# A top-32 attention kernel: flagged groups of tiles are recounted, and only short tiles are searched

## The chip, the cores and the metric

The kernel runs on one core of one Trainium2 chip. The time is the device time of one execution, in microseconds (us); the figure compared is the median of several runs. Five engines work beside each other and meet at semaphores: PE (TensorE, matrix multiplication), DVE (VectorE, elementwise work and searching), ACT (ScalarE, activations and copies), POOL (GpSimd) and SP (SyncE, which issues DMAs). An engine's *queue* or *sequencer* runs the instructions that do no arithmetic on tiles: waits, drains, branches, register loads; they are marked DVEq, ACTq and so on.

## The reference, cut to what matters

The model is a deformable convolution, two layers of top-k self-attention with a top-k feed-forward, and a mixture of experts. Only the attention concerns us. `x` has shape (8, 3136, 64), with 8 heads of 8 channels, so 64 pairs of image and head, and there are two layers:

```python
q, kk, v = (proj(wq), proj(wk), proj(wv))
scale = jnp.asarray(1.0 / np.sqrt(Hd), x.dtype)
scores = jnp.einsum('bhqd,bhkd->bhqk', q, kk) * scale
vals, idx = jax.lax.top_k(scores, k)          # k = 32 of 3136
w = jax.nn.softmax(vals, axis=-1)
vg = jnp.take_along_axis(v[:, :, None, :, :], idx[..., None], axis=3)
out = jnp.einsum('bhqk,bhqkd->bhqd', w, vg)
```

Each of the 3136 rows of scores keeps its 32 largest values, and the rest count for nothing.

## The kernel before

`heads` loops over the 64 pairs of image and head in eight iterations of eight (`attend`), once in each layer. A head's scores are 25 tiles of 128 rows (the last has 64) by 3136 columns in fp32. So there are 2 x 64 x 25 = 3200 tiles in all. The work on a tile runs through the engines like this:

- PE makes the scores (`scores`, L289) and ACT copies them to `S`, a ring of 8 tiles (`keep`, L421). ACT may overwrite a slot only when the check of the group of the tile that held it is done (`s_free`).
- DVE cuts each row into 32 chunks of 98 columns and takes the 8 largest of each with MAX8 (`part_top`, L510). They go to `C` ordered by rank: first the largest of every chunk, then the second of every chunk, up to the eighth.
- `candidates` (interleaved with the `part_top` of the next tile) makes a row's list: the first three ranks, 96 values, and the 8 largest of the ranks four to eight, which `lower` (L529) puts into the 8 places ahead of them. Three rounds of MAX8 (L537) and MATCH_REPLACE8 (L538) on these 104 values, and one last MAX8 (L542), give the 32 largest, `M8`. The 32nd is the row's threshold.
- The mask `Z` (1 where a score is below the threshold) is made by POOL (L232) or ACT (L430), in a fixed order of makers.
- `doubt` (L546) marks a row where the list may have lost something: the largest eighth value of any chunk, or the eighth value of `lower`, is still above the threshold after the rounds. The rounds overwrite places of the list that they have taken.
- PE adds the marks of a group up (`flag`), DVE brings the sums of a group to `FI` (`collect`), and `check` reads them. There are six groups a head (`CHECKS`): five of four tiles and one of five, so 768 checks in all. A check comes three tiles after its group's last one, at chunk 24, in DVE's own order of work. When the group has a mark, DVE waits for the group's masks, and loads each tile's count into a register (`value_load`, L572), tests it (L573) and runs `search` on a marked tile: three times MATCH_REPLACE8 and MAX8 over the full 3136 columns, and then a new mask.
- The `part_top` at that place releases the group (`s_free`). PE then uses the masks (`fill`, L327 and L336, in the order `shifted`, `masked`), ACT takes exponentials (L451), and PE forms the weighted sums (`values`, L372).

What follows the check on DVE is the next chunks of the current tile; who waits for it is ACT's `keep` (it needs `s_free`), PE's `fill`, and through them everything else.

Of the kernel before, what the change touches and what calls it, by code (L numbers as in the profile page):

```python
# [4 lines left out]
F32 = mybir.dt.float32  # L5
BF16 = mybir.dt.bfloat16
FP8 = mybir.dt.float8e4
U8 = mybir.dt.uint8
I32 = mybir.dt.int32
ALU = mybir.AluOpType  # L10
ACT = mybir.ActivationFunctionType
AX = mybir.AxisListType

BATCH, CH, HGT, WID = 8, 64, 56, 56
TOK = HGT * WID
# [6 lines left out]
NT = -(-TOK // 128)  # L22
TOKP = NT * 128
TOPK = 32
CHUNKS = 32
# [3 lines left out]
def tile_rows(t):  # L29

    return min(128, TOK - 128 * (t % NT))
# [27 lines left out]

CHUNK = TOK // CHUNKS  # L60
TIERS = 3
TOP_AT = 8
LOW_AT = TOP_AT + TIERS * CHUNKS
RANKED = TOP_AT + 8 * CHUNKS
RING = 8
MASKS = 10
MAKERS = "PAPPAPPPAP"
# [41 lines left out]
def piece_of(k):  # L109

    end = CHUNK * (k + 1)
    return next(c for c in range(AP) if CW * sum(PIECES[:c + 1]) >= end)


def attend(nc, m, base, n):
# [4 lines left out]
    with semaphores(nc, *names) as sems, nc.Block() as block:  # L120
# [39 lines left out]
        def side(i):  # L160
            return i % 2

        def slot(t):
            return t % RING

        def maker(tile):
            return MAKERS[tile % MASKS]

        def mask_at(tile):
            x = tile % MASKS  # L170
            k = sum((MAKERS[y] == "A") == (MAKERS[x] == "A") for y in range(x))
            return (m.ZA if MAKERS[x] == "A" else m.Z)[:, k, :]
# [11 lines left out]
        def mask_freed(tile):  # L184

            i, t = divmod(tile - MASKS, NT)
            if (i, t // 4) not in sets:
                return 0
            return first_unit[set_index(i, t // 4) + 1]
# [305 lines left out]
        @block.vector  # L495
        def _(dve):
            count = [0]

            def chained(op):

                if count[0]:
                    dve.wait_ge(step, count[0])
                count[0] += 1
                op().then_inc(step, 1)

            def part_top(tile, k, checked=False):
                rows = tile_rows(tile % NT)
                if k == 0 or piece_of(k) > piece_of(k - 1):
                    dve.wait_ge(a_ev, AP * tile + piece_of(k) + 1)
                ins = dve.max(m.C[0:rows, tile % 2, TOP_AT + k:RANKED:CHUNKS],  # L510
                              m.S[0:rows, slot(tile), CHUNK * k:CHUNK * k + CHUNK])
                if k == CHUNKS - 1:
                    ins.then_inc(tops, 1)
                if checked:
                    ins.then_inc(s_free, 1)

            def candidates(tile):

                i, t = divmod(tile, NT)
                rows = tile_rows(t)  # L520
                C = m.C[0:rows, tile % 2, :]
                few = C[:, 0:LOW_AT]

                def top(r):
                    return m.M8[0:rows, side(i), t, 8 * r:8 * r + 8]

                def lower():
                    dve.wait_ge(tops, tile + 1)
                    return dve.max(C[:, 0:8], C[:, LOW_AT:RANKED])  # L529

                def last():
                    return dve.tensor_reduce(m.C8[0:rows, t:t + 1], C[:, RANKED - CHUNKS:RANKED], AX.X, ALU.max)

                steps = [lambda: chained(lower), lambda: chained(last)]
                for r in range(4):
                    if r < 3:
                        steps.append(lambda r=r: chained(lambda: dve.max(top(r), few)))  # L537
                        steps.append(lambda r=r: chained(lambda: dve.match_replace(few, top(r), few, LOW)))  # L538

                def final():  # L540
                    dve.wait_ge(step, count[0])
                    dve.max(top(3), few).then_inc(found, 1)  # L542

                def doubt():
                    dve.wait_ge(found, tile + 1)
                    dve.tensor_scalar(m.VI[0:rows, t:t + 1], m.C8[0:rows, t:t + 1], C[:, 7:8],  # L546
                                      m.M8[0:rows, side(i), t, 31:32], ALU.max, ALU.is_gt).then_inc(viol, 1)

                def mask():
                    if mask_freed(tile):  # L550
                        dve.wait_ge(e_mm, mask_freed(tile))
                    dve.tensor_scalar(mask_at(tile)[0:rows, :], m.S[0:rows, slot(tile), :],
                                      m.M8[0:rows, side(i), t, 31:32], None, ALU.is_lt, saturate=False).then_inc(z_dve, 1)
                return steps + [final, doubt] + ([mask] if maker(tile) == "D" else [])

            def collect(i, g):

                done = len(CHECKS) * i + g + 1
                at = slice(CHECKS[g][0], CHECKS[g][-1] + 1)
                dve.wait_ge(flag_mm, done)  # L560
                dve.tensor_copy(m.FI[32:33, at], flags[:, at]).then_inc(flag_in, 1)
                dve.tensor_reduce(m.FI[32:33, 31:32], flags[:, at], AX.X, ALU.max).then_inc(flag_in, 1)

            def check(i, g):

                checked = CHECKS[g]
                dve.wait_ge(flag_in, 2 * (len(CHECKS) * i + g + 1))
                flagged = nc.vector.value_load(m.FI[32:33, 31:32], min_val=0, max_val=128)
                with nc.vector.If(flagged > 0):
                    masks_made(dve, NT * i + checked[-1])  # L570
                    for t in checked:
                        n_t = nc.vector.value_load(m.FI[32:33, t:t + 1], min_val=0, max_val=128)  # L572
                        with nc.vector.If(n_t > 0):  # L573
                            search(i, t)

            def search(i, t):
                rows = tile_rows(t)
                S = m.S[0:rows, slot(NT * i + t), :]
                M8 = m.M8[0:rows, side(i), t, :]
                dve.drain()  # L580

                for r in range(1, 4):
                    dve.match_replace(S, M8[:, 8 * r - 8:8 * r], S, LOW)
                    dve.drain()
                    dve.max(M8[:, 8 * r:8 * r + 8], S)
                    dve.drain()
                Z = mask_at(NT * i + t)[0:rows, :]
                dve.tensor_scalar(Z, S, M8[:, 31:32], None, ALU.is_lt, saturate=False)
                dve.drain()
                dve.scalar_tensor_tensor(Z, S, LOW, Z, ALU.is_gt, ALU.mult, saturate=False)  # L590
                dve.drain()

            for tile in range(TILES):
                steps = candidates(tile - 1) if tile else []
                for k in range(CHUNKS):
                    checked = False
                    for g in range(len(CHECKS)):
                        before = tile - LATE - CHECKS[g][-1]
                        if k == 14 and before >= 0 and before % NT == 0:
                            collect(before // NT, g)  # L600
                        if k == 24 and before >= 0 and before % NT == 0:
                            check(before // NT, g)
                            checked = True
                    part_top(tile, k, checked)
                    if k % 2 == 1 and steps:
                        steps.pop(0)()
                for remaining in steps:
                    remaining()
            if n:
                for remaining in candidates(TILES - 1):  # L610
                    remaining()
                collect(n - 1, len(CHECKS) - 1)
                check(n - 1, len(CHECKS) - 1)
                dve.drain().then_inc(s_free, 1)
# [14 lines left out]
def attend_memory(nc, ctx, m):  # L629
    for name, shape, dt in (  # L630
            ("Q", [128, 2, TOK], BF16), ("K", [128, 2, TOK], BF16), ("V9", [128, NT * (HD + 1)], F32),
            ("V1", [128, 2, NT, 32], F32), ("S", [128, RING, TOK], F32), ("Z", [128, MASKS - MAKERS.count("A"), TOK], FP8), ("ZA", [128, MAKERS.count("A"), TOK], BF16),
            ("W", [128, 4, 2, QW], F32), ("O4", [128, QW], F32), ("OS", [HD + 1, 2, QW], F32),
            ("C", [128, 2, RANKED], F32), ("C8", [128, NT], F32), ("M8", [128, 2, NT, 32], F32),
            ("VI", [128, NT], F32), ("FI", [33, 32], I32), ("P", [128, 2, 3, 4], BF16), ("R", [128, 2, 4], F32),
            ("NEG", [128, 128], BF16), ("identb", [128, 128], BF16)):
        m[name] = ctx.enter_context(nc.sbuf_tensor(name, shape, dt))

# [1605 lines left out]
```

## Time and profile before

| | |
|---|---|
| median of 3 runs | 31025.67 us (30994.74 to 31053.72) |
| the profiled execution | 31029.18 us |
| its span, first to last instruction | 31027.1 us |
| DVE busy | 27113.2 us, 87% of the span |
| PE busy | 25435.5 us, 82% |
| ACT busy | 23763.4 us, 77% |
| POOL busy | 19632.6 us, 63% |
| mean granted TensorE clock | 0.906 |

The profile is one execution, and the median of the runs is 3.5 us below it. Busy times are unions of an engine's instructions; waits, drains, branches and register loads are not counted as busy, so an engine that stands still behind them is idle with the note "issue".

### The profile page before, as it was taken

The numbers are of one execution on the slowest core, as the hardware profiler recorded it, in microseconds if no ns is written. First come the engines' busy times: TensorE is split into PE (matmuls) and PEld (weight loads), VectorE is DVE, ScalarE is ACT, GpSimd is POOL, SyncE is SP. The second block draws the span as 40 slices with busy tenths as digits, with TensorE's granted clock in tenths as the row PEclk, the third lists the DMA queues.
The fourth block names the chain that finished last, engine by engine and source line by source line (L and its number), as shares of the span: only waits on it lengthen the run. The fifth ranks groups of instructions, "written<-read, shape, count | busy, mean of one in ns | idle before, by whom it ended". The sixth has DMA issues, their size and how long they took to land. (4 is left out here: it accounts for less than half of the span.)

```text
span 31027.1 us, 621399 instructions
## 1 busy us (share of the span) xinstructions
PE 25435.5 (82%) x191144; PEld 11618.2 (37%) x191145; DVE 27113.2 (87%) x155048; ACT 23763.4 (77%) x28857; POOL 19632.6 (63%) x7792
## 2 busy tenths in 40 slices
PE   7968877788888888888857888788888887888868
PEld 5743333333333333333323333333333333333322
DVE  6769899998989898989868989898999898999975
ACT  2238887788888888988827989798888887898833
POOL 0027776677777767777706777677777776777710
PEclk8989998899999989999968999899999898999979
DMA  1010000000000000000010000000000000000011
GB/s 47 13 66 6 6 5 6 5 6 5 6 6 6 6 5 6 6 6 6 5 62 23 6 6 6 6 6 5 6 6 6 5 6 5 6 6 6 5 39 58
DMA packets 125487, 383.03 MB, mean 12 GB/s; under 512 B 24964, under 2 KB 83220, under 8 KB 110040
## 3 DMA queue, kind: packets, MB, share of 16 engines
q1 hardware_dynamic: 118968, 324.00, 3.2%
q8 instruction: 1550, 25.40, 0.4%
q14 instruction: 2537, 20.78, 0.2%
q10 hardware_dynamic: 2432, 12.85, 0.1%
HBM read 207.77 MB, written 129.00 MB: 11 GB/s over the span
## 5 line engine op out<-in xcount | busy, mean ns | idle before, releaser
L232 POOL TENSOR_SCALAR Z<-S,M 128x3136 uint8<-128x3136 f32 (+1 forms) x2240 | 18390.0, 8215 | 6158.8 <-PE banks L336 5796.4
L510 DVE MAX8 C<-S 128x8 f32<-128x98 f32 x102400 | 19758.1, 252 | 1931.8 <-ACT S L421 1788.7
L421 ACT COPY S<-banks 128x896 f32<-128x896 f32 (+1 forms) x12800 | 10266.9, 820 | 1936.2 <-DVE C L510 673.0
L451 ACT ACTIVATE W<-banks 128x1024 f32<-128x1024 f32 (+1 forms) x9524 | 9796.2, 1029 | 1716.2 <-PE banks L336 1650.5
L327 PE MATMUL banks<-Q,K 99*128 99x512 bf16 (+2 forms) x22550 | 6433.5, 370 | 2667.2 <-ACT S L421 1407.7
L289 PE MATMUL banks<-K,Q 96*128 96x448 bf16 x22400 | 6577.1, 371 | 1457.6 <-ACT W L451 554.4
L372 PE MATMUL banks<-W,V 128*32 128x512 f32 (+1 forms) x45100 | 6840.7, 586 | 108.9 <-ACT W L454 78.9
L336 PE MATMUL banks<-NEG,Z 128*128 128x128 bf16 (+1 forms) x56300 | 6027.2, 224 | 0.0
L336 PEld LDWEIGHTS banks<-NEG,Z 128*128 128x128 fp8e4 x56300 | 4596.7, 101 | 1765.5 <-issue 263.2
L336 PE MATMUL banks<-NEG,ZA 128*128 128x128 bf16 (+1 forms) x24150 | 4782.3, 223 | 0.0
L327 PEld LDWEIGHTS banks<-Q,K 99*128 99x128 bf16 (+1 forms) x22550 | 1635.5, 99 | 7457.9 <-ACT S L421 3618.0
L289 PEld LDWEIGHTS banks<-K,Q 96*128 96x128 bf16 x22400 | 1627.0, 100 | 4085.8 <-ACT S L421 2049.3
L430 ACT ACTIVATE ZA<-S,M 128x3136 bf16<-128x3136 f32 (+1 forms) x960 | 2809.3, 2926 | 2.9 <-DVE M L542 2.9
L336 PEld LDWEIGHTS banks<-NEG,ZA 128*128 128x128 bf16 (+1 forms) x24150 | 2332.5, 101 | 715.9 <-issue 84.8
L537 DVE MAX8 M<-C 128x8 f32<-128x104 f32 x9600 | 2402.9, 250 | 1.6
L538 DVE MATCH_REPLACE8 C<-M,C 128x104 f32<-128x104 f32 x9600 | 2402.5, 250 | 0.0
L372 PEld LDWEIGHTS banks<-W,V 128*32 128x32 f32 x45100 | 1128.2, 111 | 1985.8 <-issue 1688.1
L892 POOL MEMSET dc_tap<- 128x5600 f32 x14 | 66.7, 4768 | 1463.4 <-PE banks L913 1318.0
L529 DVE MAX8 C<-C 128x8 f32<-128x160 f32 (+1 forms) x3200 | 986.6, 308 | 1.6
L950 ACT ACTIVATE dc_d<-banks,c_omb 128x224 f32<-128x224 f32 x378 | 169.1, 448 | 1031.9 <-PE banks L902 1030.4
L924 PE MATMUL banks<-dc_g,c_wcv 128*128 128x224 f32 x2800 | 781.5, 361 | 104.1 <-DVE dc_g L1013 104.1
L382 PE MATMUL banks<-O,c_fold 128*9 128x512 f32 (+1 forms) x1804 | 835.6, 545 | 36.6 <-ACT O L462 34.7
(219 smaller groups left out, 17005.0 us busy)
## 6 DMA issues: line engine op xcount, KB each, us to landing
K<-k_parts SPq DMA_DIRECT2D x130, 147.0 KB
Q<-q_parts SPq DMA_DIRECT2D x130, 147.0 KB
q_parts<-pj_parts SPq DMA_DIRECT2D x24, 784.0 KB, 4.7
k_parts<-pj_parts SPq DMA_DIRECT2D x24, 784.0 KB, 7.7
V<-v_rows SPq DMA_DIRECT2D x130, 112.5 KB, 7.5
v_rows<-pj_vt SPq DMA_DIRECT2D x8, 1800.0 KB, 11.8
att<-OS SPq DMA_DIRECT2D x772, 18.0 KB
K<-k_parts SPq DMA_DIRECT2D x130, 98.0 KB
```

The source lines that it names most:

```text
L232: pool.tensor_scalar(mask_at(tile)[0:rows, :].bitcast(U8), m.S[0:rows, slot(tile), :], m.M8[0:rows, side(i), t, 31:32], None, ALU.is_lt).t ...
L289: mm = pe.matmul(bank[pair(score_at[a]) + j][0:rows, 0:CW], m.Q[0:ZERO_TO, side(i), 128 * t:128 * t + rows], m.K[0:ZERO_TO, side(i), at:at ...
L327: pe.matmul(bank[b + x // per][0:rows, at:at + w], m.K[0:MAX_AT + 3, side(i), 128 * k:128 * k + rows], m.Q[0:MAX_AT + 3, side(i), QW * g:Q ...
L336: mm = pe.matmul(bank[b + x // per][0:rows, at:at + cols], mask_at(NT * i + t)[:, 128 * k:128 * k + rows], m.NEG[:, 0:cols], start=False, ...
L372: mm = pe.matmul(psO[32 * (k % 4):32 * (k % 4) + 32, 0:w], m.V1[0:rows, side(i), k, :], m.W[0:rows, at, x // per, w * (x % per):w * (x % p ...
L421: act.copy(m.S[0:rows, slot(tile), at:at + CW * w].rearrange("p (a n) -> p a n", a=w), m.AB[0:rows, pair(score_at[a]):pair(score_at[a]) + ...
L430: act.activation(mask_at(tile)[0:rows, :], m.S[0:rows, slot(tile), :], ACT.Relu, bias=m.M8[0:rows, side(i), t, 31:32], scale=-1.0).then_in ...
L451: ins = act.activation(m.W[:, e % 4, 0:n_banks, :], m.AB[:, b:b + n_banks, :], ACT.Exp)
L510: ins = dve.max(m.C[0:rows, tile % 2, TOP_AT + k:RANKED:CHUNKS], m.S[0:rows, slot(tile), CHUNK * k:CHUNK * k + CHUNK])
L529: return dve.max(C[:, 0:8], C[:, LOW_AT:RANKED])
L537: steps.append(lambda r=r: chained(lambda: dve.max(top(r), few)))
L538: steps.append(lambda r=r: chained(lambda: dve.match_replace(few, top(r), few, LOW)))
```

## The change

Two things are changed, and both are in DVE's program. First, the layout of `C`: the 96 values of the first three ranks come first, the 8 values of `lower` come behind them, and the list of the rounds is the 96 and the first seven of `lower`, 103 values. The eighth value of `lower` stays out of the rounds, and `doubt` compares it, as it is, with the threshold.

Second, a flagged group is recounted. For each of its tiles DVE runs one `tensor_scalar` over the 3136 columns, which writes the mask again and adds up, per row, how many scores are below the threshold. Six small instructions turn the counts into one flag for each tile and each block of 32 partitions. Then each tile's four flags are loaded into registers and added, and `search` runs only where a row has more than 32 scores at or above its threshold.

```diff
-TOP_AT = 8
-LOW_AT = TOP_AT + TIERS * CHUNKS
-RANKED = TOP_AT + 8 * CHUNKS
+LOW_AT = TIERS * CHUNKS
+FEW = LOW_AT + 7
+RANKED = 8 * CHUNKS
...
-                ins = dve.max(m.C[0:rows, tile % 2, TOP_AT + k:RANKED:CHUNKS],
+                ins = dve.max(m.C[0:rows, tile % 2, k:RANKED:CHUNKS],
...
-                few = C[:, 0:LOW_AT]
+                few = C[:, 0:FEW]
...
-                    return dve.max(C[:, 0:8], C[:, LOW_AT:RANKED])
+                    return dve.max(C[:, LOW_AT:LOW_AT + 8], C[:, LOW_AT:RANKED])
...
-                    dve.tensor_scalar(m.VI[0:rows, t:t + 1], m.C8[0:rows, t:t + 1], C[:, 7:8],
+                    dve.tensor_scalar(m.VI[0:rows, t:t + 1], m.C8[0:rows, t:t + 1], C[:, FEW:FEW + 1],
...
-                    for t in checked:
-                        n_t = nc.vector.value_load(m.FI[32:33, t:t + 1], min_val=0, max_val=128)
-                        with nc.vector.If(n_t > 0):
+                    recount(i, checked)
+                    for x, t in enumerate(checked):
+                        short = [nc.vector.value_load(m.CI[32 * q:32 * q + 1, x:x + 1], min_val=0, max_val=1)
+                                 for q in range(4)]
+                        with nc.vector.If(short[0] + short[1] + short[2] + short[3] > 0):
                             search(i, t)
+
+            def recount(i, checked):
+                dve.memset(m.CN[:, :], float(TOK))
+                dve.drain()
+                for x, t in enumerate(checked):
+                    rows = tile_rows(t)
+                    dve.tensor_scalar(mask_at(NT * i + t)[0:rows, :], m.S[0:rows, slot(NT * i + t), :],
+                                      m.M8[0:rows, side(i), t, 31:32], 0.0, ALU.is_lt, ALU.add,
+                                      accum_out=m.CN[0:rows, x:x + 1], saturate=False)
+                dve.drain()
+                dve.tensor_scalar(m.CT[:, :], m.CN[:, :], TOK - TOPK - 0.5, None, ALU.is_lt)
+                dve.drain()
+                dve.transpose(m.CN[:, :], m.CT[:, :])
+                dve.drain()
+                dve.tensor_reduce(m.CT[:, 0:1], m.CN[:, :], AX.X, ALU.max)
+                dve.drain()
+                dve.transpose(m.CN[:, :], m.CT[:, :])
+                dve.drain()
+                dve.tensor_copy(m.CI[:, :], m.CN[:, 0:8])
+                dve.drain()
```

Three small tiles, `CN`, `CT` and `CI`, are added to the memory.

## Rows read from the trace of the kernel before

**Rows 1.** Windows over the attention of the two layers: busy us (instructions) by engine.

```profile
core 0: us, PE busy (x) PEld busy (x) DVE busy (x) ACT busy (x) POOL busy (x), PEclk, DMA share, GB/s
2100.00:15500.00 13400.00, 11207.06 (x88178) 4910.22 (x88178) 12201.07 (x73046) 11290.55 (x13424) 9763.21 (x3878) 0.92 0.02 6
17000.00:29700.00 12700.00, 10663.59 (x84461) 4677.46 (x84461) 11550.61 (x69694) 10795.29 (x12837) 9299.96 (x3705) 0.92 0.02 6
```

**Rows 2.** The same for two iterations of eight heads, first check to first check.

```profile
18064.72:19644.05 1579.33, 1388.64 (x11015) 608.29 (x11014) 1444.11 (x9097) 1410.07 (x1679) 1216.69 (x484) 0.94 0.02 6
24632.18:26411.15 1778.97, 1401.80 (x11011) 615.34 (x11010) 1624.05 (x9174) 1411.73 (x1679) 1216.60 (x484) 0.89 0.02 5
```

**Rows 3.** The same two windows, DVE's L590 (once in each search) alone.

```profile
18064.72:19644.05 1579.33, 0.00 (x0) 0.94 0.02 6
24632.18:26411.15 1778.97, 23.98 (x7) 0.89 0.02 5
```

**Rows 4.** DVE's groups in the iteration without a search: count, busy, mean ns, idle before.

```profile
L510 DVE MAX8 C<-S 128x8 f32<-128x98 f32 (+1 forms) x6401 | 1235.9, 252 | 126.3 <-ACT S L421 122.2
L537 DVE MAX8 M<-C 128x8 f32<-128x104 f32 (+1 forms) x600 | 150.1, 250 | 0.1
```

**Rows 5.** Timeline of DVE around one flagged check: start, us, instruction, idle before it.

```profile
2667.39 0.74 DVE L510 MAX8 C<-S 128x8 f32<-128x98 f32 x4
2670.49 0.09 DVE L583 MATCH_VALUE_LOAD S<-M,S 128x8 f32 x1 [2.36 <-issue]
2670.57 3.41 DVE L583 MATCH_REPLACE8 S<-M,S 128x3136 f32<-128x3136 f32 x1
...
2693.62 3.42 DVE L590 SCALAR_TENSOR_TENSOR ZA<-S,ZA 128x3136 bf16<-128x3136 f32 x1
2697.94 0.76 DVE L510 MAX8 C<-S 128x8 f32<-128x98 f32 x4 [0.89 <-issue]
```

**Rows 6.** Timeline of ACT at the same check.

```profile
2674.45 1.02 ACT L451 ACTIVATE W<-banks 128x1024 f32<-128x1024 f32 x1
2698.28 0.91 ACT L421 COPY S<-banks 128x896 f32<-128x896 f32 x1 [22.81 <-DVE C L510]
```

**Rows 7.** DVE's groups by shape over the whole span: the search.

```profile
L585 DVE MAX8 M<-S 128x8 f32<-128x3136 f32 x138 | 473.0, 3428 | 11.1 <-issue 0.9
...
L588 DVE TENSOR_SCALAR Z<-S,M 128x3136 fp8e4<-128x3136 f32 x32 | 59.3, 1853 | 3.4 <-issue 1.0
```

**Rows 8.** Line 583 alone: ns min/median/max, then what ended DVE's idle before it.

```profile
L583 DVE MATCH_VALUE_LOAD S<-M,S x138: 92/92/93, 2670.5 to 29415.1; 128x8 f32 x138
...
  issue: 117.7, 40
  POOL Z L232: 28.3, 7
  ACT ZA L430: 16.9, 5
```

**Rows 9.** DVE's L510 by shape over the whole span: the idle time before it.

```profile
L510 DVE MAX8 C<-S 128x8 f32<-128x98 f32 x98304 | 18991.8, 253 | 1931.8 <-ACT S L421 1788.7 <-issue 77.7
```

**Rows 10.** DVE's sequencer, lines 572 and 573: ns min/median/max.

```profile
L572 DVEq TENSOR_LOAD <-FI x188: 296/301/484, 2667.8 to 29429.6; - x188
L572 DVEq FUSED_REGOPS  x188: 183/183/183, 2668.2 to 29429.9; - x188
L572 DVEq SEQ_ASSERT  x188: 23/23/33, 2668.4 to 29430.2; - x188
...
L573 DVEq COMPARE_BRANCH  x188: 43/56/74, 2668.4 to 29430.2; - x188
```

**Rows 11.** Small DVE operations by shape over the whole span.

```profile
L532 DVE TENSOR_REDUCE C<-C 128x1 f32<-128x32 f32 x3072 | 514.2, 167 | 0.0
...
L529 DVE MAX8 C<-C 128x8 f32<-128x160 f32 x3072 | 947.7, 308 | 0.0
```

More of the change, by code:

```diff
@@ L634, in attend_memory @@
             ("C", [128, 2, RANKED], F32), ("C8", [128, NT], F32), ("M8", [128, 2, NT, 32], F32),
-            ("VI", [128, NT], F32), ("FI", [33, 32], I32), ("P", [128, 2, 3, 4], BF16), ("R", [128, 2, 4], F32),
+            ("VI", [128, NT], F32), ("FI", [33, 32], I32), ("CN", [128, 32], F32), ("CT", [128, 32], F32), ("CI", [128, 8], I32), ("P", [128, 2, 3, 4], BF16), ("R", [128, 2, 4], F32),
             ("NEG", [128, 128], BF16), ("identb", [128, 128], BF16)):
```

## The prediction, made before the changed kernel ran

> **What bounds the kernel now.** I read the windows first. The attention of the two layers takes 26,100 us of the 31,027 us span, and DVE is busy there for 91% of the time, PE for 84%, ACT for 85% [rows 1]. Then I compared two iterations of eight heads. One has no search and takes 1579.33 us; one has seven and takes 1778.97 us [rows 2, 3]. PE, ACT and POOL are busy equally long in both, so the 199.6 us are time in which they wait: 28.5 us per search. Without a search the cadence is 1579.33 / 200 = 7.9 us a tile, with DVE busy for 7.2 us, and its idle time is ended by ACT's copies [rows 2, 4]. So in quiet heads DVE, ACT and PE hold each other up, and at a flagged check DVE alone sets the time.
>
> One such check shows how. DVE has its last MAX8 at 2667.39, searches from 2670.49 to 2697.04, which is 26.55 us, and resumes at 2697.94 [rows 5]. ACT has 7 us of other work, then waits 22.81 us for the slot that the check releases [rows 6]. A stall of DVE longer than those 7 us stops the whole chain, and the granted clock is 0.94 in the quiet iteration and 0.89 in the other [rows 2], so the cover is mostly given back. I therefore take the loss as the stall less a constant. The stall is on average 26.55 us of search, 1.0 us of waiting for masks (28.3 + 16.9 us over 46 searches), and (117.7 + 77.7) / 46 = 4.2 us of "issue" [rows 8, 9], 31.8 us together; 28.5 us reach the span, so the constant is 3.3 us.
>
> **How often.** The 138 rounds of L583 are 46 searches, and the 188 register loads are the tiles of the flagged groups [rows 8, 10]. What the change does to these depends on the data, so I computed the scores from the reference's inputs and applied both rules to every row. The old rule marks 47 rows, in 46 tiles of 45 groups, 37 of four tiles and 8 of five: 188 tiles, as in the trace. The new rule adds one row, in a group of its own: 46 groups, 192 tiles. All but that row are marked by a chunk whose eighth value is above the threshold, and such a chunk rarely holds a ninth. Only 7 tiles in flagged groups have a row with more than 32 scores at or above its threshold. So 39 of 46 searches go, and 46 recounts come.
>
> **The change part by part.**
>
> *Searches*: 39 x 26.55 = -1035 us, all from a stretch where nothing covers them.
>
> *Count instructions*: 192 over 3136 columns. None in the trace accumulates. The nearest rows are the same operation without the sum, 1.85 us, and MAX8, a search over a row of the same width, 3.43 us [rows 7]. I take 3.43, since a running sum over a row is nearer to MAX8, which also carries a result along the row: 192 x 3.43 = +659 us. The ends are 192 x 1.85 = 355 and, with a read-out of the sum as long as a 160-column MAX8 (0.31 us [rows 11]), 718 us. The Trainium skill (VectorE: DVE Perf Modes, section "The perf-mode tier table") lists an fp32 tensor_scalar at two elements a cycle and tensor_reduce at one, and does not list the form that does both; by the first entry the term would be 355 us, by the second 659 us.
>
> *Register loads*: this part speaks against the change. The old code makes one load per tile of a flagged group; its "issue" idle, jump and entry included, is 195.4 / 188 = 1.04 us a tile [rows 8 to 10]. The new code makes four. A further load costs its 0.301 + 0.183 + 0.023 us [rows 10] and, as I estimate from the 0.89 us between search and MAX8 [rows 5], of which 0.56 us are the four instructions, some 0.03 us between instructions: 0.60 us. Three additions at about the price of a branch, 0.05 us, come to 0.15. So a tile costs 1.04 + 1.80 + 0.15 = 2.99 us, and 192 tiles 574 us, against 195: +379 us. DVE stands still behind a drain, so nothing hides this. Ends: if a further load costs only its 0.301 us, +179 us; if it costs the full 1.04 us, +603 us.
>
> *The tail of the recount*: five small operations at 0.17 us (nearest row: TENSOR_REDUCE of 32 columns [rows 11]), a shorter memset, and seven drains of 0.08 us, the gap between two operations of the search (of its 26.55 us, 3 x (0.09 + 3.41 + 3.43) + 1.85 + 3.42 = 26.06 us are work [rows 5, 7], and the rest is seven gaps). That is 1.5 us a group, +69 us in all; between 40 and 100 us.
>
> *One more flagged group*: 1.0 us of masks less the constant 3.3 us, -2 us.
>
> *Always on the path*: the seven operations of the rounds read 103 columns, not 104. From 104 to 160 columns MAX8 grows from 250 to 308 ns [rows 4, 11], about 1 ns a column, so 7 x 3200 x 1 ns = 22 us of DVE busy time. In quiet heads DVE waits for ACT anyway (122.2 us in 200 tiles [rows 4]), so I take -4 us, between 0 and -22. The new places in `C` change no instruction's shape; I price them at nothing.
>
> *Waits*: no semaphore is added or moved. Behind the recount on DVE are the rest of the tile's chunks; behind it on other engines is what waits now, ACT's copies and PE's masks. A flagged group without a search would stall DVE for 1.0 + 4 x 3.43 + 1.5 + 4 x 2.99 = 28.2 us, where a searched one stalls it for 31.8 us now: the stall gets hardly shorter, and stays far above the 7 us that the ring covers.
>
> Sum: -1035 + 659 + 379 + 69 - 2 - 4 = +66 us. On the profiled execution (31,029.18 us) that gives 31,095; on the median, 3.5 us lower, 31,092. I predict 31,092 us.
>
> **The rivals.**
>
> *The count runs at two columns a cycle.* For: the plain form does so on the same tiles [rows 7]. Against: it has a sum to carry. The count term is 355 us, and the time 31,092 - 304 = 30,788 us, faster.
>
> *The further loads cost only their TENSOR_LOAD.* For: the rest may run beside the next load. Against: in the row for a single load the parts add up without overlap. 31,092 - 200 = 30,892 us, faster.
>
> *The larger skipped block stalls every check.* 722 of the 768 checks jump over the block, which grows from some 100 to some 160 instructions. A jump over one search costs up to 0.89 - 0.56 = 0.33 us when DVE is empty [rows 5, 10]; at the check, queued MAX8s cover it, and the idle "issue" before L510, 77.7 us in all, is accounted for by the returns from 45 flagged groups [rows 9]. If a jump outlasts the queued work by 0.33 us, 722 x 0.33 = +238 us: 31,330 us, slower. It decides from the point where the jump takes longer than the MAX8s queued ahead (about four, 0.74 us [rows 5]). The Trainium skill (Runtime: NRT & Kernel Launch, section "Instruction fetch mechanics") says that a taken branch whose target is outside the two fetched pages waits for the fetch; that would be this rival, and no row of the trace shows it at a check.
>
> *The recount frees no tile.* If its counts came out short for every marked tile, 39 searches stay: 31,092 + 1,035 = 32,127 us.
>
> **How the numbers follow.** The forecast has 0.74, two columns 0.15, cheap loads 0.05, the skipped block 0.04, no tile freed 0.02. The forecast's own range is 30,980 to 31,200, mostly from the loads (a third of the way to either end) and the count's read-out. The range for 8 in 10 reaches down to the two-column case: 30,780 to 31,200. A measurement of this kernel tells about 0.2%, 62 us, from no change; the forecast lies at that edge, so its chance splits into 0.40 slower, 0.32 same and 0.02 faster. With the rivals: faster 0.22, same 0.32, slower 0.46.
>
> **What would show it.** The changed profile should have 21 rounds of MATCH_REPLACE8 over 3136 columns instead of 138; 192 TENSOR_SCALARs with a sum, at 3.43 us (1.85 us would be the first rival); 768 loads in flagged groups, with some 0.6 us from one to the next; and an unflagged check without idle time on DVE. A quiet iteration should still take about 1579 us; if it changes by over 4 us, the part that I call always on the path is wrong. If the 46 stalls average far from 29 us, a term above is mis-sized.

## The result, and the profile after

| | before | after |
|---|---|---|
| median | 31031.1 us (4 runs) | 31405.81 us (31400.53 to 31418.29, 4 runs) |
| ratio | | 1.0122, 95% interval 1.0105 to 1.014 |
| span of the profiled execution | 31027.1 us | 31416.5 us |
| DVE busy | 27113.2 us | 26752.1 us |
| mean granted clock | 0.906 | 0.901 |

The changed kernel is 1.2% slower: the medians lie 375 us apart, and by the interval of the ratio the difference is 326 to 434 us. The forecast of 31,092 us had the right sign but only 66 us of it, and the measured time lies above the range. DVE does 361 us less work, and yet the span grows by 389 us. So idle time of DVE has been added, and its groups say where. Here are DVE's groups of the changed kernel by shape over the whole span (count, busy us, mean ns, idle us before them and what ended it):

```profile
L510 DVE MAX8 C<-S 128x8 f32<-128x98 f32 x98304 | 18969.9, 253 | 2731.2 <-issue 1394.6 <-ACT S L421 1278.0
L583 DVE TENSOR_SCALAR_CACHE_REDUCE Z<-S,M 128x3136 fp8e4<-128x3136 f32 x132 | 454.4, 3476 | 3.6
...
L607 DVE MAX8 M<-S 128x8 f32<-128x3136 f32 x21 | 72.0, 3427 | 1.6
L605 DVE MATCH_REPLACE8 S<-M,S 128x3136 f32<-128x3136 f32 x21 | 71.6, 3409 | 0.0
...
L583 DVE DVE_READ_ACCUMULATOR Z<-S,M 128x1 f32 x132 | 10.9, 83 | 0.0
...
L579 DVE MEMSET CN<- 128x32 f32 x46 | 3.9, 85 | 79.6 <-POOL Z L232 66.3 <-ACT ZA L430 13.0 <-issue 0.3
```

The first row is the one to read. Before the chunks' MAX8s DVE now stands still for 1394.6 us with the note "issue", that is, waiting for nothing that the profile shows. It was 77.7 us [rows 9]. The wait for ACT's copies fell from 1788.7 to 1278.0 us in the same row: part of the new idle time takes the place of the old.

The searches went as forecast: 21 rounds in L605 and L607, which is 7 searches, where there were 138 rounds [rows 7, 8]. The flagged groups are 46, by the count of the MEMSET.

This is a flagged group without a search, in DVE's timeline (start us, us, instruction, idle before it), to be laid next to [rows 5]:

```profile
2668.96 0.09 DVE L579 MEMSET CN<- 128x32 f32 x1
2669.16 3.48 DVE L583 TENSOR_SCALAR_CACHE_REDUCE Z<-S,M 128x3136 fp8e4<-128x3136 f32 x1
2672.57 0.09 DVE L583 DVE_READ_ACCUMULATOR Z<-S,M 128x1 f32 x1
2672.57 3.48 DVE L583 TENSOR_SCALAR_CACHE_REDUCE Z<-S,M 128x3136 fp8e4<-128x3136 f32 x1
...
2683.74 0.21 DVE L593 STREAM_TRANSPOSE CN<-CT 128x32 f32<-128x32 f32 x1
2684.02 0.17 DVE L595 CAST CI<-CN 128x8 int32<-128x8 f32 x1
2697.45 1.73 DVE L510 MAX8 C<-S 128x8 f32<-128x98 f32 x10 [13.25 <-issue]
```

From 2668.96 to 2697.45 are 28.5 us without a search. Before, the same check took 29.8 us with one, from the end of the last MAX8 (2667.39 + 0.74) to 2697.94 [rows 5]. The sixteen loads and four tests, with the way back to the chunks, are the 13.25 us at the end: 3.31 us a tile.

And here is what the prediction priced at nothing, a check that is **not** flagged. This is DVE at the fifth check of an iteration in which nothing is flagged, first in the kernel before, then after:

```profile
18187.23 0.26 DVE L546 TENSOR_SCALAR VI<-C,M 128x1 f32<-128x1 f32 x1
18187.40 1.35 DVE L510 MAX8 C<-S 128x8 f32<-128x98 f32 x7
```

```profile
18432.65 0.25 DVE L546 TENSOR_SCALAR VI<-C,M 128x1 f32<-128x1 f32 x1
18432.82 0.74 DVE L510 MAX8 C<-S 128x8 f32<-128x98 f32 x4
18436.16 1.08 DVE L510 MAX8 C<-S 128x8 f32<-128x98 f32 x6 [2.60 <-issue]
```

Four MAX8s that were issued ahead of the branch run, and then DVE is empty for 2.60 us before the first MAX8 behind the skipped block. I counted these over the trace: a chunk's MAX8 that waits for no semaphore, and starts more than 0.2 us after DVE's previous instruction, within 6 us of the load of an unflagged check. Before, no unflagged check of 723 has such idle time; after, 362 of 722 have it, 805 us in all. Of the 96 places of a check in the program (48 in each layer), 46 have it every time, 36 never, and 14 once or twice, for some 0.3 us. The iteration that [rows 2] shows without a search takes 1594.62 us in place of 1579.33, with PE, ACT and POOL busy for about as long as before. In it 23 checks have such idle time, 53 us, so that the 15.3 us which reach the span are 0.29 of it. The window over it (columns as there):

```profile
18311.78:19906.40 1594.62, 1394.97 (x11013) 611.90 (x11010) 1440.66 (x9097) 1410.22 (x1678) 1216.55 (x484) 0.94 0.02 6
```

### The profile page after: what moved, and what is told of

Same layout as the page of the kernel before. It is cut to its first block and busy times, and to the rows that moved or that the text cites. A ratio compares the mean times of both kernels' runs of the same rounds, so it can differ in the third digit from the quotient of the medians.

```text
span 31416.5 us, 623538 instructions
## 1 busy us (share of the span) xinstructions
PE 25509.5 (81%) x191144; PEld 11651.7 (37%) x191145; DVE 26752.1 (85%) x155279; ACT 23769.5 (76%) x28857; POOL 19630.5 (62%) x7792
## 5 line engine op out<-in xcount | busy, mean ns | idle before, releaser
L510 DVE MAX8 C<-S 128x8 f32<-128x98 f32 x102400 | 19736.6, 252 | 2731.2 <-issue 1394.6
L538 DVE MATCH_REPLACE8 C<-M,C 128x103 f32<-128x103 f32 x9600 | 2396.1, 250 | 0.0
L537 DVE MAX8 M<-C 128x8 f32<-128x103 f32 x9600 | 2393.9, 249 | 1.6
```

Of the source, the lines that this page charges most:

```text
L510: ins = dve.max(m.C[0:rows, tile % 2, k:RANKED:CHUNKS], m.S[0:rows, slot(tile), CHUNK * k:CHUNK * k + CHUNK])
```

## The experiments

Three theories stood at the start of the experiments. JUMP: jumping over the longer block costs time at unflagged checks. LAYOUT: the new order of `C` and the 103 columns cost it. WORK: the recount and the loads in flagged groups cost all of it. The *block* is the code behind a check's test, which DVE jumps over when nothing is flagged. Its length is given in instructions of DVE, waits, drains and loads included, for a group of four tiles, with the group of five in brackets: 101 (126) before, 162 (199) after. *Idle time at unflagged checks* is counted as above.

### e1_pad: the kernel before with a longer block

```diff
                         with nc.vector.If(n_t > 0):
                             search(i, t)
+                    with nc.vector.If(flagged > 127):
+                        for _ in range(59 if len(checked) == 4 else 71):
+                            dve.memset(m.PD[:, :], 0.0)
```

> The kernel before, with 59 memsets (71 in the group of five tiles) added at the end of each check's block, inside a test that is never true, so that the block that an unflagged check jumps over is as long as in the changed kernel; nothing of them runs. Theory JUMP (the longer block makes the jump itself cost about 2.3 us at part of the checks): some 340 of the 723 unflagged checks leave DVE idle for about 2.3 us with nothing awaited, 780 us together, and the time rises by about 250 us over the kernel before (31,200 to 31,400). Rival LAYOUT (the new order of C and the 103 columns cost it) and rival WORK (the recount and the loads in flagged groups cost it all): the time of the kernel before, within 30 us, and no such idle time.

Measured: 31,170.97 us against 31,016.24 us, ratio 1.0052 (1.0035 to 1.0069), +155 us. Idle time without a cause stands at 261 of 723 unflagged checks, 599 us, where there was none. The chunks' row of this kernel, to be compared with [rows 9]:

```profile
L510 DVE MAX8 C<-S 128x8 f32<-128x98 f32 x98304 | 18970.7, 253 | 2090.3 <-ACT S L421 1330.6 <-issue 697.9
```

"issue" rises by 620 us and the wait for ACT falls by 458 us; the difference, 162 us, is close to the 155 us. Nothing of the padding ran, so the length of a block that is jumped over is enough. That is JUMP in kind, but not in size: 261 checks and not 340, and a time just below the 31,200 to 31,400 us that it gave. On the span about 0.25 of the idle time is left (0.18 to 0.36 by the interval), since DVE would have waited for ACT anyway for much of it.

### e2_layout: the layout and the test of the eighth value alone

```diff
-                    recount(i, checked)
...
+                    for t in checked:
+                        n_t = nc.vector.value_load(m.FI[32:33, t:t + 1], min_val=0, max_val=128)
+                        with nc.vector.If(n_t > 0):
+                            search(i, t)
```

> The changed kernel's layout of C and its test of the eighth lower value, with the check and the search of the kernel before: every marked tile is searched. JUMP and WORK: 47 searches in place of 46, so the kernel before plus 28 us, within 0.2% of it, and no idle time without a cause at unflagged checks. LAYOUT: about 250 us over the kernel before.

Measured: 31,028.77 us against 31,016.24 us, ratio 1.0003 (0.9993 to 1.0013). LAYOUT falls. The rows of its L590 (here L610) show 33 and 14 searches, 47 with the one more that the new rule marks:

```profile
L610 DVE SCALAR_TENSOR_TENSOR Z<-S,Z 128x3136 fp8e4<-128x3136 f32 x33 | 113.0, 3425 | 2.5
...
L610 DVE SCALAR_TENSOR_TENSOR ZA<-S,ZA 128x3136 bf16<-128x3136 f32 x14 | 47.9, 3425 | 1.1
```

### e5_nosearch: the flagged groups' work without long jumps

This kernel leaves out the search; the recount, its loads and its tests stay.

```diff
                         with nc.vector.If(short[0] + short[1] + short[2] + short[3] > 0):
-                            search(i, t)
+                            dve.drain()
```

> The changed kernel with the search left out: the recount, its loads and its tests run, and a short tile keeps the list and the mask it has, so that part of the computation is missing. A block holds some 86 instructions (104 in the group of five), shorter than in the kernel before. Theory JUMP: no idle time without a cause at unflagged checks; what is left is the work of the flagged groups, which the changed kernel's trace puts at 1651 us with 186 us of searches in it, so 1465 us against 1483 us before: the time of the kernel before less some 20 us, about 31,000 us. Rival WORK (the flagged groups cost the whole rise of 378 us, the jumps nothing): the changed kernel less 7 x 28.5 us, 31,205 us.

Measured: 30,986.74 us against 31,010.1 us, ratio 0.9992 (0.9983 to 1.0002), -23 us (-53 to +6), as JUMP expected; WORK expected 31,205 us and falls. Its chunks' row:

```profile
L510 DVE MAX8 C<-S 128x8 f32<-128x98 f32 x98304 | 18983.9, 253 | 2471.3 <-ACT S L421 1788.6 <-issue 620.9
```

At unflagged checks 9 us of idle time are left, so "issue" is here almost wholly the loads and tests of the flagged groups: 612 us, or 3.19 us for each of the 192 tiles. With 7 searches at 28.5 us put back (200 us), the work of the flagged groups makes -23 + 200 = +177 us. What is left of the 375 us, some 200 us, is the jumps' share, known to some 60 us by the intervals of the two ratios. That agrees with e1_pad: 805 us of idle time at 0.25 are 201 us. That the two come so close is luck.

### pad30 and pad150: other lengths of the block

The kernel before with 28 or 148 never-run memsets in each block, as in e1_pad.

> The kernel before with 28 never-run memsets in each block: 131 instructions (156). With no such idle time at 101 (126) instructions and about 2.3 us at 261 of 723 checks at 162 (199), JUMP by length expects a number between, 60 to 200 checks, and 20 to 100 us over the kernel before.

> The kernel before with 148 never-run memsets in each block: 251 instructions (276). JUMP by length expects idle time at most of the 723 checks. If its price is a fixed one a jump, it stays at 2.3 us each, some 1500 us in all and 300 to 450 us on the span; if it grows with the length, it is 3 to 5 us each and more on the span.

Each has one run, beside runs of the kernel before from 30,986 to 31,039 us with a median of 31,010.1 us, so pad30's 40 us are hardly clear of them:

| kernel | block, four (five) tiles | unflagged checks with idle time | us of it | mean us | time over before |
|---|---|---|---|---|---|
| e5_nosearch | 86 (104) | 28 | 9 | 0.3 | |
| before | 101 (126) | 0 | 0 | | |
| pad30 | 131 (156) | 80 | 150 | 1.9 | 40 us |
| e1_pad | 162 (199) | 261 | 599 | 2.3 | 155 us |
| pad150 | 251 (276) | 708 | 1680 | 2.4 | 350 us |

```profile
L510 DVE MAX8 C<-S 128x8 f32<-128x98 f32 x98304 | 18885.9, 252 | 2400.3 <-issue 1836.4 <-ACT S L421 534.2
```

The row is pad150's. The mean price of one jump that stalls goes from 1.9 to 2.4 us and doesn't grow in step with the length; the number of jumps that pay it does, from none at 101 (126) to 708 at 251 (276). Those are all that the count can see: the other 15 are the last checks of an iteration, with no chunk behind them. The share that reaches the span is 350 / 1680 = 0.21: the wait for ACT has shrunk from 1788.7 to 534.2 us.

What DVE waits for can be read from the packets that bring instructions. The profile's page lists them by queue (packets, MB, share of the DMA engines), first for the kernel before, then for pad150:

```profile
q14 instruction: 2537, 20.78, 0.2%
```

```profile
q14 instruction: 3433, 28.12, 0.3%
```

At 150 more instructions in each of 768 blocks there are 896 more packets, one for every 129 instructions added, though the padding never runs. Nearly all packets of this queue are 8 KB, and the trace has the time of each. In the changed kernel the idle time ends 1.2 to 1.55 us after such a packet has landed at 346 of the 362 unflagged checks that have it (797 of the 805 us); in e1_pad at 260 of 261, and in pad150 at all 708. Of all the chunks' MAX8s in the changed kernel only one in 26 starts at that distance from a landing. So the idle time is a wait for instructions; that the packets are DVE's own is inferred from their growing with DVE's code.

### e3_split: two short jumps in place of a long one

```diff
-                        if k == 24 and before >= 0 and before % NT == 0:
-                            check(before // NT, g)
-                            checked = True
+                        if k in (18, 24) and before >= 0 and before % NT == 0:
+                            check(before // NT, g, 0 if k == 18 else 1)
+                            checked = k == 24
```

> The changed kernel with each check's block cut in two behind two tests of the same register: the recount and the first two tiles at chunk 18, the other two or three tiles at chunk 24. The same work runs in flagged groups, and each jump is over some 70 to 105 instructions in place of 160 to 200. JUMP: no idle time without a cause at unflagged checks, and about 250 us less than the changed kernel, 31,150 us; what is left over the kernel before is the work in flagged groups. LAYOUT and WORK: the time of the changed kernel, 31,400 us.

Measured: 31,385.21 us, ratio 1.0119 (1.0102 to 1.0136): nothing is won. JUMP's expectation fails, and the time is the one that LAYOUT and WORK gave; it is the trace that still shows the jumps. By the same count idle time stands at 468 unflagged checks now, 570 us in all, a mean of 1.2 us, all of it behind the second of the two jumps; 467 of these end 1.2 to 1.55 us after the landing of a packet. The first MAX8 behind the first jump waits for a semaphore and so isn't counted; the profile puts 328 us more before it, at 497 checks, down to "issue". The chunks' row shows about as much "issue" as the changed kernel has:

```profile
L510 DVE MAX8 C<-S 128x8 f32<-128x98 f32 x98304 | 18930.1, 253 | 2664.6 <-issue 1451.0 <-ACT S L421 1182.3
```

So the reading "a jump under some 126 instructions is free" is wrong. Two of some 70 to 105 instructions, six chunks apart (0.73 us from branch to branch, by the median), are not free.

### e6_oneload: one load a tile

```diff
-                dve.tensor_copy(m.CI[:, :], m.CN[:, 0:8])
+                for q in range(4):
+                    dve.tensor_copy(m.CQ[0:1, q, :], m.CN[32 * q:32 * q + 1, 0:8])
                 dve.drain()
+                dve.tensor_reduce(m.CI[0:1, :], m.CQ[0:1, :, :].rearrange("p q x -> p x q"), AX.X, ALU.max)
+                dve.drain()
...
+                        short = nc.vector.value_load(m.CI[0:1, x:x + 1], min_val=0, max_val=1)
+                        with nc.vector.If(short > 0):
```

> The changed kernel with one register load a tile in place of four: four copies of 8 columns and one reduction bring the flags of the four blocks of partitions together. The block is some 128 instructions (154). If the loads cost what the changed kernel's trace shows (3.2 us a tile, against 1.04 us before), the flagged groups cost 192 x 2.2 us less and 46 x 1 us more, 380 us less than in the changed kernel, and the shorter jumps cost about half as much, some 100 us less: about 30,920 us. If the loads are cheap and the jumps are not: about 31,250 us.

Measured: 30,804.06 us against 31,010.1 us, ratio 0.9933 (0.9917 to 0.995). It is faster than both kernels. It came out 116 us below what I expected. Its "issue" is 308.5 us, of which 151 us are at 105 unflagged checks, and the other 158 us make 0.82 us a tile. So the jumps' idle time fell by 654 us, a quarter of which is 164 us where I expected some 100, and a load with its test cost 0.22 us less than the 1.04 us that I took, 42 us over 192 tiles. That covers 106 of the 116 us.

```profile
L510 DVE MAX8 C<-S 128x8 f32<-128x98 f32 x98304 | 19011.9, 253 | 2055.5 <-ACT S L421 1674.1 <-issue 308.5
```

### e4_marked, e7_apart and e8_apart_oneload: only marked tiles are recounted

```diff
                     for t in parts[part]:
                         n_t = nc.vector.value_load(m.FI[32:33, t:t + 1], min_val=0, max_val=128)
                         with nc.vector.If(n_t > 0):
+                            recount(i, t)
+                            short = [nc.vector.value_load(m.CI[32 * q:32 * q + 1, 0:1], min_val=0, max_val=1)
+                                     for q in range(4)]
+                            with nc.vector.If(short[0] + short[1] + short[2] + short[3] > 0):
                                 search(i, t)
```

`recount` here counts one tile, and one transpose and one reduction bring its flags together; the check is cut into parts of at most two tiles at chunks 18 and 24 (16, 20 and 24).

> Only a marked tile is recounted (one count, four loads, and a search if it is short); the blocks hold at most two tiles, some 100 instructions, and stand at chunks 18 and 24 (16, 20 and 24 in the group of five). A flagged group without a search should stall DVE for 4 x 1.04 us of loads and tests, 3.6 us of counting, 1 us of small operations, 2.6 us of four loads and 1 us of masks, 12 us in place of 30. JUMP with WORK: 46 x 9 us + 7 x 26.5 us = 600 us in place of 1311 us, so about 30,320 us. LAYOUT: some 250 us more, 30,570 us.

Measured: 30,518.57 us against 31,016.24 us, ratio 0.9844 (0.9828 to 0.9861), 200 us above what I expected of JUMP with WORK. Again there is idle time at 508 of 722 unflagged checks, 643 us, at a mean of 1.27 us; a quarter of that are 160 us. As in e3_split, the count leaves out MAX8s that wait for a semaphore; with those that the profile puts down to "issue" it is 886 us. In e7_apart the parts stand at chunks 16 and 30 (16, 23 and 30).

> The kernel with the recount of marked tiles alone (two blocks of some 100 instructions a check), its blocks moved from chunks 18 and 24 to 16 and 30 (16, 23 and 30 in the group of five), so that the two jumps lie about 3.3 us apart in place of 1.5 us. That kernel left DVE idle without a cause at 508 of 722 unflagged checks, 643 us. SUM (what counts is how many instructions are passed over in a short time, since the program must catch up): fewer than 250 checks, about 250 us, and 100 us less time, 30,420 us. EACH (each jump has its own price, by its length): again some 500 checks and 30,520 us.

Measured: 30,479.61 us against 31,043.46 us, ratio 0.9817 (0.9801 to 0.9833). By the count neither expectation holds as a whole: 595 checks have idle time, as EACH would have it, but 366 us in all, nearer to SUM, with a mean of 0.61 us. The packets take the two kinds of idle time apart. What ends 1.2 to 1.55 us after a landing is found at 82 checks, 68 us, where e4_marked has it at 508 checks, 600 us; for the wait for instructions, SUM holds. The time lies between the two expectations. The other 297 us are gaps of about 0.5 us, and they come with the check's load. In the sequencer's rows it starts 0.04 us after the end of the reduction that writes what it reads, at all 722 unflagged checks; in the kernel before, where ten chunks lie between, it starts 1.24 us after it at 708 of 723. One unflagged check in DVE's timeline shows how little is queued ahead of the load at 13,023.50 (L562 is the reduction):

```profile
13023.31 0.14 DVE L562 TENSOR_REDUCE FI<-banks 1x1 int32<-1x4 f32 x1
13023.49 0.43 DVE L510 MAX8 C<-S 128x8 f32<-128x98 f32 x2
13023.83 0.07 DVE L538 MATCH_VALUE_LOAD C<-M,C 128x8 f32 x1
13023.89 0.25 DVE L538 MATCH_REPLACE8 C<-M,C 128x103 f32<-128x103 f32 x1
13024.66 0.43 DVE L510 MAX8 C<-S 128x8 f32<-128x98 f32 x2 [0.51 <-issue]
```

> The same with one load a marked tile in place of four, the flags of the four blocks of partitions brought together by four copies and a reduction. By the loads' price of 0.6 us each against some 0.2 us a copy: 46 x 1 us less than with the blocks apart alone, about 50 us, 30,370 us under SUM and 30,470 us under EACH.

Measured: 30,422.8 us, ratio 0.9796 (0.978 to 0.9813), the fastest, 57 us under e7_apart. One load in place of four was worth the 50 us that were expected. Idle time stands at 685 unflagged checks, 449 us, most of it (358 us) again the gaps of about 0.5 us. Its counts (L596) are 33 + 14, one a marked tile, where the changed kernel makes 192:

```profile
L596 DVE TENSOR_SCALAR_CACHE_REDUCE Z<-S,M 128x3136 fp8e4<-128x3136 f32 x33 | 114.6, 3474 | 74.1 <-issue 49.9 <-POOL Z L232 16.8 <-ACT ZA L430 7.5
...
L596 DVE TENSOR_SCALAR_CACHE_REDUCE ZA<-S,M 128x3136 bf16<-128x3136 f32 x14 | 48.7, 3476 | 69.1 <-issue 48.1 <-POOL Z L232 15.3 <-ACT ZA L430 5.6
```

## Why the prediction was wrong, point by point

**How often: right.** 46 groups, 192 counts, 768 loads and 21 rounds of search, all as counted from the inputs.

**The searches: right.** They kept their price, and 39 went.

**The count: right.** It ran at the pace of MAX8. The two count rows of the timeline above start 3.41 us apart; with the 3.43 us that I took from MAX8, 192 of them made 659 us, and with the measured distance they make 655. The read-out of the sum (83 ns) lies beside the next count. The rival with two columns a cycle falls: the plain form on the same tiles took 1853 ns [rows 7], the form with the sum 3476. The Trainium skill (VectorE: DVE Perf Modes, section "The perf-mode tier table") has no entry for this form; in this trace it behaves as the table's entry for tensor_reduce.

**The tail: right.** From the end of the last count to the end of the CAST, the five operations and their drains take some 1.3 us, and the MEMSET with its drain 0.2 us, against 1.5.

**The loads: somewhat too low.** I took 2.99 us a tile; e5_nosearch shows 3.19, some 40 us more in all. The parts of a load, in the sequencer's rows of the changed kernel:

```profile
L573 DVEq TENSOR_LOAD <-CI x768: 299/312/537, 2684.3 to 29816.9; - x192
L573 DVEq FUSED_REGOPS  x768: 183/183/203, 2684.6 to 29817.3; - x192
L573 DVEq SEQ_ASSERT  x768: 23/23/33, 2684.8 to 29817.5; - x192
...
L575 DVEq FUSED_REGOPS  x192: 114/114/114, 2687.0 to 29817.5; - x192
```

Four times the first three, none beside another, and the sum of the flags in one FUSED_REGOPS. The rival with cheap loads falls. The median hides two kinds of load: 430 took about 0.30 us, as priced, and 338, the third of every tile and the first of 146 tiles, about 0.53 us. These are some 75 us more than priced, and the other parts came out some 35 us cheaper. Why there are two kinds is open.

**The masks: too low.** The MEMSET waits 79.3 us for masks of POOL and ACT; I had carried over 45.2 us [rows 8]. The flagged groups together therefore rose by some 177 us (e5_nosearch with the searches put back), where the sum said 70: 40 of the 107 us are the loads and 34 the masks. The remaining third isn't settled; it is of the size that the interval of e5_nosearch leaves open.

**Always on the path: right in itself.** e2_layout shows no difference that can be measured. But the test that I gave for it, a quiet iteration within 4 us of 1579, came out at 1594.62 us for another reason.

**The larger skipped block: this is the step that failed.** I set it to zero in the sum, and gave it 0.04 as a rival with 0.33 us a jump. The argument was that 723 jumps over 101 or 126 instructions left no idle time on DVE, and that queued MAX8s cover a jump. That was true of the old length and says nothing of a longer one. The measured price is 2.2 to 2.3 us, seven times mine, at half of the checks; the point from which I said the rival decides, a jump longer than the 0.74 us of queued work, was passed. It gives some 200 us of the 375. Of the idle time only about a quarter reaches the span, which I hadn't allowed for either: I would have put all of it on the path. That my rival's 238 us lie near these 200 us is luck, since the price, the number of jumps and the share were all different.

The Trainium skill (Runtime: NRT & Kernel Launch, section "Instruction fetch mechanics") named the mechanism: a taken branch whose target isn't among the fetched pages waits for the fetch. These runs agree: the stalls come with the length, at the same places of the program, and end 1.2 to 1.55 us after a packet of instructions has landed. They differ from its figure. By its pages of 256 instructions, two of them held, a jump over fewer than 256 would stay within the window once the second page is in, and here 131 to 156 already stall 80 checks and two jumps of 70 to 105 some 468. With the 128 or so instructions of a packet of this queue in place of 256, the same rule fits single jumps: no stall up to 126 instructions, some from about 128 (e6_oneload) on, and one at every check that can be counted at 251 (276). That two packets are held is inferred from these counts.

**Slips of the sums.** Seven gaps in 0.49 us are 0.07 us each, not 0.08, and the loads' lower end is +178 us, not +179; neither matters.

## What to carry to other kernels

Code that an engine jumps over isn't free: before a block behind a rare test grows, compare its length with jumps that the trace shows to be free, and put no price from a shorter jump on a longer one. Work that runs rarely should also be written short: here a recount of marked tiles alone (47 counts in place of 192), with one register load in place of four and in blocks set apart, turned a loss of 1.2% into a gain of 2.0%. Most of that is work that no longer runs, since idle time at unflagged checks fell only from 805 to 449 us. And a stall on an engine that waits for another anyway reaches the span only in part, here 0.21 to 0.29 of it, while a stall of some 30 us at a flagged check reached it for the most part.

## What the runs showed of the hardware that I had not expected

- A taken branch on DVE left the engine empty for 1.9 to 2.4 us on average, beyond the four queued MAX8s, at 0 of 723 checks with 101 (126) instructions skipped, 80 with 131 (156), 261 with 162 (199) and 708 with 251 (276). Two jumps of some 70 to 105 instructions with six chunks between them left it empty for 1.2 us at 468 checks, behind the second.
- Instructions that are jumped over were fetched all the same: 115,200 more of them came with 896 more packets of 8 KB. The first MAX8 behind a jump that stalled started 1.2 to 1.55 us after the landing of such a packet.
- A check's load that follows the writing of its value by two chunks started 0.04 us after that writing had ended and left DVE empty for about 0.5 us; ten chunks behind it, queued work covered the load.
- A tensor_scalar with a running sum over 128 x 3136 fp32 took 3476 ns, against 1853 ns without it, and a separate read-out of 83 ns that lay beside the next one.
- Loading a value from a tile into a register of DVE took 0.30 or 0.53 us, then 0.18 + 0.02 us, one after the other; four of them and a test made 3.19 us a tile.
